# A Trainium2 decoder kernel: fewer filler products, spread bias columns, and the leaf mixture evaluated by tokens with precomputed weight products

## What was changed

Fillers are removed or moved in seven places. The twelve bias columns of layer 1's feed-forward part are formed in three places in place of one, four of them right after the last heads of the cross-attention before, and are copied in two instructions; they now have a bank region of their own. In the last part, the products of query and router weights and of leaf and output weights are formed behind the last heads, while the outputs are being scaled. The residual itself is multiplied by the centred router product, so that tokens lie on the partitions at once; the inverse deviation comes in as the scale of the sigmoid, as one column per token tile, and the variance as one-column products. Each tree level is one VectorE instruction in place of two, on gates and complements that lie interleaved. The leaf probabilities meet the product of leaf and output weights and are added, in PSUM, to the turned residual.

```diff
...
-        F1_BIAS = small(700, 12)
+        F1_BIAS, F1_BIAS_BANK = small(700, 12), PS[:, 6, 496:508]
...
-        f3_leaf_t = arena(1792, 2, 256)
-        f3_other = arena(2304, 2, 256)
+        f3_turned, f3_products, f3_routers, f3_base = arena(1536, 384), arena(1920, 512), arena(2432, 256), arena(2688, 256)
+        f3_values = f3_products[:, T:2 * T].rearrange("p (i d) -> p i d", i=2)
+        f3_branches = arena(2944, 2, 256, 2)
+        f3_leaf0, f3_leaf1, f3_leaf_t = arena(3968, 2, 256), arena(4480, 2, 256), arena(4992, 2, 256)
...
+            keep_warm(pe, 1, 0)
             turn_weighed(pe, last, last)
-            keep_warm(pe, 26 if count > HEADS else 8, 0)
 
 
         def turn_outputs(pe, tokens, groups):
@@ -1181,6 +1182,20 @@
                                            scalar=0.1767766952966369, in1=x2_decays[:, n, :], op0=ALU.mult,
                                            op1=ALU.mult).then_inc(blocks_weighted, 1)
 
+        def key_biases(pe, keys):
+            for i in keys:
+                last = nc.tensor.matmul(F1_BIAS_BANK[:, 4 + i:5 + i], W("f1_K", 128 * i, 128), C("f1_b2"), start=True, stop=True)
+            if i == 7:
+                last.then_inc(f1_biases_ready, 1)
+
+        def descend(level, parents, children, tiles):
+
+            n, t = 2 ** level, slice(tiles.start, tiles.stop)
+            above = parents[:, t, 0:n].rearrange("p t (n o) -> p t n o", o=1)
+            nc.vector.tensor_tensor(children[:, t, 0:2 * n].rearrange("p t (n b) -> p t n b", b=2),
+                                    above.to_broadcast([128, len(tiles), n, 2]), f3_branches[:, t, n - 1:2 * n - 1, :],
+                                    ALU.mult).then_inc(leaf_step, 1)
+
...
+            act.wait_ge(f1_biases_copied, 2)
...
-                sp.wait_ge(copied_by_vector, 5)
+                sp.wait_ge(copied_by_scalar, 5)
+                sp.wait_ge(copied_by_vector, 6)
...
                 pe.wait_ge(prepared_by_scalar, 3)
-                keep_warm(pe, 5, 7)
                 pe.wait_ge(residual_ready, 1)
                 norm_centre(pe, X[:, :])
-                keep_warm(pe, 6, 7)
+                keep_warm(pe, 3, 7)
...
                 norm_variance(pe, 2)
-                keep_warm(pe, 33, 3)
+                keep_warm(pe, 12, 3)
...
                 heads_on_tensor(pe, 0, 16, 1, 5, 8, causal=True)
+                keep_warm(pe, 8, 0)
                 turn_outputs(pe, OT[:, 0], 4)
...
-                keep_warm(pe, 5, 7)
+                keep_warm(pe, 3, 7)
...
                 heads_on_tensor(pe, 32, 16, 3, 21, 24, masked=True)
+                for i, (name, bias) in enumerate((("f1_r", "f1_b1"), ("f1_v", "f1_b1"), ("f1_s", "f1_b1"), ("f1_1", "f1_b2"))):
+                    last = nc.tensor.matmul(F1_BIAS_BANK[:, i:i + 1], W(name), C(bias), start=True, stop=True)
+                last.then_inc(f1_biases_ready, 1)
                 turn_outputs(pe, OT[:, 0], 12)
                 keep_warm(pe, 3, 7)
...
                 norm_variance(pe, 6)
-                for i, (name, bias) in enumerate((("f1_r", "f1_b1"), ("f1_v", "f1_b1"), ("f1_s", "f1_b1"), ("f1_1", "f1_b2"))):
-                    nc.tensor.matmul(PS[:, 6, i:i + 1], W(name), C(bias), start=True, stop=True)
-                for i in range(8):
-                    last = nc.tensor.matmul(PS[:, 6, 4 + i:5 + i], W("f1_K", 128 * i, 128), C("f1_b2"), start=True, stop=True)
-                last.then_inc(f1_biases_ready, 1)
-                keep_warm(pe, 4, 7)
+                keep_warm(pe, 13, 7)
                 pe.wait_ge(normed, 7)
                 nc.tensor.matmul(PS[:, 2, 0:T], W("f1_r"), XN[:, :], start=True, stop=True).then_inc(f1_projected, 1)
                 nc.tensor.matmul(PS[:, 3, 0:T], W("f1_v"), XN[:, :], start=True, stop=True).then_inc(f1_projected, 1)
                 nc.tensor.matmul(PS[:, 0, 0:T], W("f1_s"), XN[:, :], start=True, stop=True).then_inc(f1_projected, 1)
-                keep_warm(pe, 12, 7)
+                keep_warm(pe, 2, 7)
+                key_biases(pe, range(4))
+                keep_warm(pe, 2, 7)
                 pe.wait_ge(value_gated, 1)
...
-                pe.wait_ge(f1_biases_copied, 1)
...
                 norm_variance(pe, 7)
-                keep_warm(pe, 12, 7)
+                key_biases(pe, range(4, 8))
+                keep_warm(pe, 4, 7)
...
-                keep_warm(pe, 34, 4)
+                keep_warm(pe, 28, 4)
...
                 heads_on_tensor(pe, 64, 32, 5, 41, 48)
+                nc.tensor.transpose(PS[:, 2, 0:128], W("f3_q"), K("ident"))
+                for half in range(2):
+                    last = nc.tensor.transpose(PS[:, 2, 128 + 128 * half:256 + 128 * half], W("f3_leaf", 128 * half, 128),
+                                               K("ident"))
+                last.then_inc(factors_turned, 1)
+                keep_warm(pe, 5, 0)
+                pe.wait_ge(factors_copied, 1)
+                nc.tensor.matmul(PS[:, 3, 0:T], f3_turned[:, 0:128], W("f3_r", 0, T), start=True, stop=True)
+                for half in range(2):
+                    last = nc.tensor.matmul(PS[:, 3, T + 128 * half:T + 128 * half + 128],
+                                            f3_turned[:, 128 + 128 * half:256 + 128 * half], W("f3_o"), start=True, stop=True)
+                last.then_inc(factors_multiplied, 1)
+                keep_warm(pe, 6, 0)
+                pe.wait_ge(factors_copied, 2)
+                nc.tensor.matmul(PS[:, 2, 0:T], K("centre"), f3_products[:, 0:T], start=True, stop=True).then_inc(factors_multiplied, 1)
+                keep_warm(pe, 2, 0)
                 pe.wait_ge(outputs_scaled, 1)
                 turn_outputs(pe, OT[:, 1], 24)
                 keep_warm(pe, 3, 7)
                 project_outputs(pe, "x3_o", 4)
-                keep_warm(pe, 19, 7)
+                keep_warm(pe, 7, 7)
                 pe.wait_ge(residual_ready, 12)
                 norm_centre(pe, X[:, :])
-                keep_warm(pe, 6, 7)
-                norm_variance(pe, 14)
-                keep_warm(pe, 15, 7)
-                pe.wait_ge(normed, 15)
-                nc.tensor.matmul(PS[:, 3, 0:T], W("f3_q"), XN[:, :], start=True, stop=True).then_inc(product_ready, 1)
-                keep_warm(pe, 6, 7)
...
-                nc.tensor.matmul(PS[:, 0, 256:511], f3_query[:, 128:256], W("f3_r"), start=True,
...
-                pe.wait_ge(leaf_step, 17)
-                nc.tensor.transpose(PS[:, 1, 0:128], f3_leaf1[:, 0, 0:128], K("ident"))
...
-                nc.tensor.transpose(PS[:, 0, 128:256], X[:, 128:256], K("ident")).then_inc(tiles_transposed, 1)
+                nc.tensor.matmul(PS[:, 0, 0:T], X[:, 0:128], f3_routers, start=True, stop=True)
+                pe.wait_ge(squares_ready, 15)
+                for t in range(TT):
+                    last = nc.tensor.matmul(PS[:, VARIANCE, t:t + 1], SQ[:, 128 * t:128 * t + 128], K("mean")[:, 0:1],
+                                            start=True, stop=True)
+                last.then_inc(variance_ready, 1)
+                nc.tensor.matmul(PS[:, 0, T:2 * T], X[:, 128:256], f3_routers, start=True, stop=True).then_inc(product_ready, 1)
+                pe.wait_ge(base_ready, 1)
+                for t in range(TT):
+                    nc.tensor.matmul(f3_tokens[t], f3_base[:, 128 * t:128 * t + 128], K("ident"),
+                                     is_transpose=True, start=True, stop=False, skip_group_check=True)
+                keep_warm(pe, 46, 7)
+                for t in range(TT):
+                    pe.wait_ge(leaf_step, 9 + t)
+                    nc.tensor.transpose(PS[:, 1 + t, 0:128], f3_leaf0[:, t, 0:128], K("ident"))
+                    nc.tensor.transpose(PS[:, 1 + t, 128:256], f3_leaf0[:, t, 128:256], K("ident")).then_inc(tiles_transposed, 1)
+                keep_warm(pe, 3, 7)
+                for t, (copied, count) in enumerate(((copied_by_scalar, 4), (copied_by_vector, 5))):
+                    pe.wait_ge(copied, count)
+                    for half in range(2):
+                        last = nc.tensor.matmul(f3_tokens[t], f3_leaf_t[:, t, 128 * half:128 * half + 128],
+                                                f3_values[:, half, :], start=False, stop=(half == 1), skip_group_check=True)
+                    last.then_inc(tokens_finished, 1)
...
                 heads_on_scalar(act, 64, 32, ROOT_HD, 41, 48)
+                act.wait_ge(factors_turned, 1)
...
                 nc.scalar.activation(SQUARE_SUMS[:, 2, :], SQUARE_SUMS[:, 1, :], ACT.Exp, scale=-0.5).then_inc(output_scale, 1)
+                act.wait_ge(factors_multiplied, 2)
...
                 act.wait_ge(centred, 13)
                 norm_square(act, PS[:, CENTRED, 0:T])
-                norm_invert(act, 14, C("eps"))
+                act.wait_ge(variance_ready, 15)
+                nc.scalar.activation(f3_rstd[:, 0, :], PS[:, VARIANCE, 0:TT], ACT.Ln, bias=C("eps")).then_inc(log_ready, 1)
+                act.wait_ge(log_ready, 15)
```

(117 more changed lines are left out.)

11 lines of the change are left out of this document (removed).

## The computation

```python
def _layernorm(x, axis=-1, eps=1e-05):
    m = jnp.mean(x, axis=axis, keepdims=True)
    v = jnp.var(x, axis=axis, keepdims=True)
    return (x - m) / jnp.sqrt(v + eps)
...
    def _L1_ffn_ref(x, v_first, capital_shares, ln1_w, ln1_b, ln2_w, ln2_b, Wr, Wv, Wo, Ws, K_rwkv, V_rwkv, conf_rwkv, W1, W2, W3, conf_trans, w_diff, W_aff, W_bridge):
...
        xln = _ln(x, ln1_w, ln1_b)
        att_out = jax.nn.sigmoid(xln @ Wr) * (xln @ Wv) @ Wo
        rwkv_state = xln @ Ws
        x = x + att_out
        h = _ln(x, ln2_w, ln2_b)
...
        hr = jnp.square(jax.nn.relu(jnp.einsum('nc,ech->enh', flat_h, K_rwkv)))
...
    def _L3_ffn_ref(x, Wq, routers, leaf_keys, leaf_values, Wout_w, Wout_b):
...
            for level in range(DEPTH):   # DEPTH = 8, M = 256 leaves
                n = 2 ** level
                half = M // (2 * n)
                g = gate[:, n - 1:2 * n - 1]
                f = jnp.stack([1.0 - g, g], axis=-1)
                f = jnp.broadcast_to(f[..., None], (BT, n, 2, half))
                lp = lp * f.reshape(BT, M)
            return lp
...
        q = jnp.einsum('btd,ed->bte', x, Wq)
        q_flat = q.reshape(Bv * Tv, d)
        gate = jax.nn.sigmoid(q_flat @ routers.T)
        leaf_prob = _leaf_probs(gate)
        ret = (leaf_prob @ leaf_values).reshape(Bv, Tv, d)
        return jnp.einsum('btd,ed->bte', ret, Wout_w) + Wout_b
...
    x = x + _L1_ffn_ref(_layernorm(x, axis=-1), ...)
...
    x = x + _L3_ffn_ref(_layernorm(x, axis=-1), ...)
```

## The kernel as it stood

| what | value |
|---|---|
| time, median of 3 runs | 396.49 us (396.38 to 396.58) |
| profiled execution | 394.73 us; span of its slowest core 393.2 us (cores 388.4 to 393.2) |
| PE busy | 353.6 us (90%), x2881 |
| VectorE (DVE) busy | 172.2 us (44%) |
| ScalarE (ACT) busy | 174.4 us (44%) |
| GpSimd (POOL) busy | 35.0 us (9%) |
| PE share of the chain that ended last | 75% |
| fillers (L381) on PE | x665, 86.8 us busy |
| activation table loads (L375, with the functions' own) | x13, mean 1283 ns |

### Its profile

One profiled execution on the slowest core, in us unless ns is written; L12 is line 12 of the kernel. 1 busy time (PEld: TensorE's weight loads), 2 busy tenths in 40 slices (PEclk: granted clock), 3 DMA queues, 4 the chain that ended last, 5 costly groups with the idle time before them and its releaser, 6 DMA issues.

```text
span 393.2 us, 8721 instructions; the slowest of 8 cores (388.4 to 393.2 us)
## 1 busy us (share of the span) xinstructions
PE 353.6 (90%) x2881; PEld 246.9 (63%) x2881; DVE 172.2 (44%) x471; ACT 174.4 (44%) x395; POOL 35.0 (9%) x100
## 2 busy tenths in 40 slices
PE   1979989889998989999999889999998999888896
PEld 1757755667664466765786677877664575444574
DVE  1432383264458325852133333535265247774322
ACT  1476255264337523441565322252157245866231
POOL 0620000042010010000011000000101020110000
PEclk9999999999999999999699999999999999999999
DMA  6999940000000000000000000000000000000000
GB/s 157 336 300 218 353 164 2 2 2 0 2 0 3 3 2 0 2 3 2 0 3 0 3 0 2 2 0 3 0 3 2 2 0 3 3 2 2 2 2 13
DMA packets 4634, 15.63 MB, mean 40 GB/s; under 512 B 651, under 2 KB 2603, under 8 KB 3952
## 3 DMA queue, kind: packets, MB, share of 16 engines
q1 hardware_dynamic: 4592, 15.08, 13.0%
HBM read 14.95 MB, written 0.13 MB: 38 GB/s over the span
## 4 chain that ended last, share of the span: by engine, by line
PE 75%; DVE 10%; issue 7%; ACT 5%; DMA 2%; DVEq 0%; SPq 0%; ACTq 0%; POOL 0%; POOLq 0%
PE banks L381 12%; PE banks L468 8%; PE banks L652 4%; PE banks L762 4%; PE banks L562 3%; PE banks L776 2%; PE banks L797 2%; DVE maxima L944 2%; PE banks L393 2%; PE banks L386 2%; PE banks L645 2%; PE banks L1055 2%; PE banks L1108 2%; PE banks L1122 2%; DMA constants<-in_consts 2%
## 5 line engine op out<-in xcount | busy, mean ns | idle before, releaser
L381 PE MATMUL banks<-constants 128*128 128x256 bf16 x665 | 86.8, 278 | 0.4 <-ACT arena L1756 0.4
L381 PEld LDWEIGHTS banks<-constants 128*128 128x128 bf16 x665 | 65.6, 100 | 16.8 <-issue 3.5
L886 ACT ACTIVATE arena<-banks 128x512 f32<-128x512 f32 x80 | 44.7, 595 | 25.8 <-PE banks L679 22.2
L944 DVE TENSOR_REDUCE maxima<-banks 128x2 f32<-128x512 f32 x73 | 47.1, 687 | 16.9 <-PE banks L562 11.8
L562 PE MATMUL banks<-key_stacks,query_stacks 64*128 64x256 bf16 x192 | 34.4, 267 | 1.2 <-ACT query_stacks L531 0.4
L652 PE MATMUL banks<-query_stacks,key_stacks 64*128 64x256 bf16 x192 | 30.1, 266 | 4.3 <-DVE maxima L944 3.1
L652 PEld LDWEIGHTS banks<-query_stacks,key_stacks 64*128 64x128 bf16 x192 | 14.2, 94 | 17.4 <-issue 17.0
L762 PE MATMUL banks<-arena,values_and_ones 128*32 128x256 f32 (+1 forms) x304 | 22.6, 381 | 0.0
L389 ACT ACTIVATE squared_tokens<-banks 128x256 f32<-128x256 f32 x13 | 5.0, 384 | 39.3 <-PE banks L386 39.3
L468 PE MATMUL banks<-query_parts,query_selectors 128*128 128x256 bf16 x144 | 20.7, 276 | 1.2 <-DVE query_parts L441 0.6
L531 ACT ACTIVATE query_stacks<-banks 128x512 bf16<-128x512 f32 (+1 forms) x26 | 13.4, 530 | 17.0 <-PE banks L468 16.7
(11 more groups left out here) (553 smaller groups left out, 632.7 us busy)
## 6 DMA issues: line engine op xcount, KB each, us to landing
weights<-in_w SPq DMA_DIRECT2D x2, 1378.0 KB, 27.1
weights<-in_w SPq DMA_DIRECT2D x1, 1636.0 KB, 20.3
weights<-in_w SPq DMA_DIRECT2D x1, 1635.5 KB, 14.3
alibi_offsets<-in_offsets SPq DMA_DIRECT2D x2, 512.0 KB
weights<-in_w SPq DMA_DIRECT2D x1, 962.0 KB, 25.3
weights<-in_w SPq DMA_DIRECT2D x1, 961.5 KB, 22.9
key_selectors<-in_kselect SPq DMA_DIRECT2D x1, 768.0 KB, 8.8
query_selectors<-in_qselect SPq DMA_DIRECT2D x1, 768.0 KB, 9.0
```

What stands on the lines that cost most here:

```text
L381: nc.tensor.matmul(PS[:, bank, 0:T], ONES16[:, 0:128], ONES16[:, 0:T], start=True, stop=True)
L886: nc.scalar.activation(PT[:, n % 8, :], turned_bank(n), ACT.Exp, scale=scale).then_inc(heads_raised, 1)
L944: last = nc.vector.tensor_reduce(top, source.rearrange("p (q k) -> p q k", q=TT), AX.X, ALU.max)
```

## Measured

Run time went down by 2.7%.

The changed kernel took 385.40 us (median of 4 runs, 385.14 to 386.61) against 396.51 us before; the ratio is 0.9726, with a 95% interval of 0.9706 to 0.9747. That is 11 us faster, inside the forecast range and 3.4 us short of the forecast gain of 14.5. In some runs further down one die ran at a mean granted clock of 0.82 to 0.94 and took up to 9% longer; ratios are formed without them.

A forecast was written before the change was run, and what follows sets the result against it. PE was taken as the spine, busy nine tenths of the span, its chain partly held by fillers. Gains of 7.7 less 0.3, 3.9, 2.0 and 1.2 sum to 14.5 us, giving 382 us, range 378 to 388.

The forecast's parts named there:

- The end: Last output projection to copy out: chain falls from 18.5 to 10.8 us, gain 7.7, less 0.3 for products formed ahead.
- The first cross-attention: Ahead of its key stacks: 33 fillers take 3.60 us, split keys should come after about 1.5, so 2.0 go.
- The experts' start: Bias products and fillers before layer 1's gated value, TensorE at its lower level there: gain 3.9 us.
- the 2.2 us that were to go at once: Experts' start: normalised tokens should be there 1.6 us after the variance, so 2.2 us go at once.
- the 2 us from full speed and fewer fillers: Experts' start: TensorE at full speed and fewer fillers give another 2 us.
- The copy of the later biases: Experts' start: a bias copy ahead of the next normalisation costs 0.3 us.
- The opening: Kernel start: removed fillers, with small cuts elsewhere, give perhaps 1.2 us, part of which weight loads may take back.
- the way to 398 us: Attention heads after the change: TensorE falls to its lower level, costing over 15 us; chance of slower 0.03.

## Looking back

### Why the prediction was right in direction and range, and 3.4 us too high in its gain

The main cause of the gain is the rework of the last part, the leaf mixture. It took 19.21 us from the start of the last output projection to the copy out, and 11.93 to 11.96 on every core of every profile that has the rework; with that rework alone the kernel took 389.34 us against 395.94. The second is the cut from 33 to 12 fillers ahead of the first cross-attention's key stacks. With these two edits and nothing else the kernel took 385.09 us, ratio 0.9729, where the whole change has 0.9726. The other edits together show no gain: the spread bias products, the opening's fillers and the small filler cuts.

**The end: right, and well sized.** The forecast put the chain behind the last output projection at 10.8 us where there were 18.5, a gain of 7.7 less 0.3. It is 11.28 us, a gain of 7.26. By its terms, forecast and measured: residual and centre 1.5 and 1.43, square and variance 1.0 and 1.20, logarithm and exponential on two columns 0.7 and 0.58, table load 1.5 and 1.58, sigmoids 0.8 and 0.48 (the second one's start overlaps the first), complements and seven levels 3.3 and 3.31, transposes to copy 2.0 and 2.70. The last term was sized too small: the final products alone took 1.10 us, with fillers of 0.33 us ahead of them. Preparing the weight products ahead of the turned outputs cost next to nothing: the stretch from the last head's turn to the end of the output projection went from 5.51 to 5.61 us, since 26 fillers stood there before. With only the fillers of the last part cut the kernel took 395.00 us and the last part 18.13. So 1.1 us of the 7.3 were waiting behind fillers, and the rest is the steps that went.

One term shows how a row and a note are read together. ScalarE ended the exponential at 373.34 us and began the first sigmoid at 374.92, and in between lie one table load of 1.283 us and one dummy activation of 0.20. The Trainium skill, page "ScalarE: Activation LUTs", section "What ACT_TABLE_LOAD costs", gives the same 1283 ns for the load, and about 1380 ns of drain besides, 2.66 us for each change of set. The trace agrees on the load and has no room for the drain; the measurement decides.

**The first cross-attention: right.** The forecast was that of 3.60 us of fillers 2.0 would go; 2.25 went, on every core, and on every core the first stack now starts 0.15 to 0.16 us after its keys are split, so it waits for them and no longer for fillers.

**The experts' start: the direction held, the reason failed.** This is the stretch from the output projection ahead of layer 1's feed-forward part to the bids. The forecast read a lower clock behind one-column products, took these for its cause, and counted 3.9 us for spreading them. Between the slowest cores the stretch gained 2.91 us, but between undisturbed cores only 0.69 (13.84 to 13.15 us). There the first projection comes 1.81 us after the variance in place of 3.03, but the gated value's product then comes 2.89 us after the projection in place of 2.61, and takes 0.67 us in place of 0.43. So of the 2.2 us that were to go at once 1.2 went on such a core, and of the 2 us from full speed and fewer fillers nothing. With all twelve bias products back in one place in the changed kernel, seven of eight cores kept the full clock and the kernel took 385.68 us. With the last part and the 33 fillers changed, and the bias products untouched, no core had the long drop any more (17.2 us for the stretch), where five of eight had it with the last part alone. So the spread was not needed for it. The profile of before already held the warning. On its core 4, which kept the full clock, the eight key-bias products and twelve fillers took 1.79 and 1.31 us, on the slowest core 2.30 and 2.44:

```profile
187.03 0.79 PE banks L1472 x8
187.81 1.79 PE banks L1474 x16
...
191.36 1.31 PE banks L381 x12
```

The granted clock in this stretch was 1.2 GHz for part of it on some cores and 2.4 GHz throughout on others, with the same instructions. That work long before the stretch changes this is shown by the kernel with the last part alone and that with the last part and the 33 fillers changed, which differ only in 21 fillers some 145 us ahead of it. That the earlier start (by 2.0 us) is what counts, and why, isn't shown. The Trainium skill, page "TensorE: Matmul & The Clock Gate", section "What's actually happening", says that the gate's own timing is free-running and isn't reset by the start of a kernel. The traces agree, in that cores running one program differed. And 0.65 us of the 0.69 are lost again behind the bids: 0.28 before the next normalisation and 0.37 in a wait before one VectorE instruction for which the profile names no releaser. The copy of the later biases, forecast at 0.3 us, cost next to nothing: on all eight cores it ended 0.1 us before the normalisation began, which began no later after the variance than before.

**The opening: wrong.** The forecast gave the removed fillers there and the small cuts elsewhere 1.2 us together. The first variance did come sooner after PE's first work, 3.23 us in place of 4.2 to 4.65. But products there ran slower. The variance product itself took 1.18 us on every core in place of 0.43 to 0.85. The two bias products of the gates took 0.87 us on every core before and now take up to 1.71 (1.03 us on the slowest core), and the eight gate products started 7.7 to 9.2 us after PE's first work where they had started 7.9 to 8.8 us after it. Then the clock fell on all eight cores for some 3.4 us from about 27 us on. The five profiled kernels that have the opening's fillers show this fall on 11 of 40 cores, the two without them on 16 of 16. Eleven fillers took 2.35 us in place of 1.20. With the fillers put back the five cores without the fall reached the first key stacks 31.3 to 32.2 us after PE's first work, the cores of the changed kernel 32.2 to 33.4. But three cores had the fall all the same, two of them set the time, and it was 386.54 us: no gain clear of noise either way.

```profile
26.32 1.13 PE banks L1356 x2
27.45 2.35 PE banks L383 x11
```

Above are two pieces of the changed kernel's chain on its slowest core. Below are the same two of the kernel before.

```profile
27.63 0.67 PE banks L1340 x2
28.30 1.20 PE banks L381 x11
```

**The drops later on: a term that was left out of the sum.** The forecast knew falls of the clock behind the bids only as the way to 398 us. They came smaller. In the changed kernel the granted clock fell near 248 us on four of eight cores. On two the fall lasted some 6.8 us (8 x 0.07 and 8 x 0.35 us in the windows below, each over 0.5, give 6.7), and these took 172.3 and 172.5 us from the bids to the last projection. On two it lasted 3.4 us, and they took 170.6 and 170.7; the four without it took 170.4. That is 2 us, on just the cores that set the time. The windows of core 5, one of the first two, show it (stretch, length, PE busy and its count, granted clock, DMA share, GB/s):

```profile
238.00:246.00 8.00, 7.98 (x85) 0.93 0.01 2
246.00:254.00 8.00, 7.91 (x45) 0.65 0.00 0
```

In the profiled spans of the slowest cores the stretch from the bids to the last projection gave back 2.87 us (172.47 in place of 169.60), the opening and small cuts gave 1.2 us less than forecast and the experts' start 1.0 less. These three are the shortfall: the spans gained 9.55 us of 14.5.

On those cores the fall has moved more than it has gone. The slowest core before had its long fall ahead of the bids and none near 248 us; the slowest core after has a short one ahead of the bids and the long one near 248. From the output projection ahead of layer 1's feed-forward part to the last projection they took 186.76 and 186.72 us. What the slowest core gained is the end and the first cross-attention. The long fall near 248 us stands on the six cores that lost the clock ahead of the bids in the two kernels with the spread bias products, and on no core of the other five kernels. With one profile of each, that the spread brings it isn't shown.

### What to carry to other kernels

When the last stages of a kernel form a chain over engines, count its steps: products of weights alone can be formed where PE only runs fillers, and choosing the layout that the output wants saves the turns at the end. When a stretch shows a lower clock on the slowest core, look at the same stretch on the other cores before counting its removal as a gain: if some run the same instructions at full speed, the instructions alone don't make the fall, and its cost may come back elsewhere. On eight cores the time is that of the slowest core, here one with the most time at the lower clock, so an edit that spares most cores may not show.

### What the runs showed of the hardware that was not expected

- The same sequence of twelve one-column products and sixteen fillers ahead of the bids ran at full clock on seven of eight cores in one kernel (the changed one with the bias products together again), and seven of eight cores lost the clock in another (the last part alone reworked): 17.2 or 15.5 us for the stretch in place of 13.84. The edits between the two are filler cuts and moves ahead of the stretch, and some behind it.
- Early fillers do not only fill: with three in place of eleven of them the variance product of the opening took 1.18 us in place of 0.43 to 0.85 in the kernel before, though the profile's granted clock reads 1.00 there. The granted clock row did not show the slow start; the durations of equal instructions did.
- A fall of 3.4 us cost 1.66 us on a stretch of products and fillers (ahead of the bids the gated value's product came 4.27 us after the first projection in place of 2.61), and at most 0.3 us near 248 us in the changed kernel (170.6 and 170.7 in place of 170.4 from the bids to the last projection). In the kernel before, the fall at that place cost 1.1 us (170.7 in place of 169.6); why it costs less after isn't shown.
